# Regrouping the expert tiles of a fused transformer block around its last attention step

### Which function is being tuned?

```python
x = x + tanh(g_xattn[1]) * cross_attention(layernorm(x), ctx, ctx)      # 16 heads of 8
xf = layernorm(x).reshape(2048, 128)
gates = xf @ gate_w + gate_b
scores, idx = top_k(gates, 2)
g = softmax(scores)                       # over the two
Wte = zeros(2048, 8).at[rows, idx].add(g)
for e in range(8):
    h = gelu(xf @ w1[e] + b1[e])
    acc += Wte[:, e, None] * (h @ w2[e] + b2[e])
x = x + tanh(g_ffn[1]) * acc
```

### What was edited?

- Four groups of tiles in place of three: tiles 0 to 2 need batches 0 to 4, tiles 3 and 4 batch 5, tiles 5 and 6 batch 6, the rest batch 7. The weight and row buffers have memory of their own, so their loads no longer wait for the end of attention.
- The fourth norm of batches 6 and 7 is done by VectorE (`late_norm`); GpSimd gives only the rstd and, for batch 7, sorts batch 6 first.
- Five result buffers (`YB`) in place of three, seven of row numbers in place of four.
- In the last step, batch 6 is placed at slot 2 and not 5, tile 1 is copied at slot 5 and not 12, and tile 0's first layer runs in two halves at slots 4 and 6 instead of after slot 10. Tile 1's first layer, the turn of tile 2 and tile 0's output come in at slot 10.
- Batch 7's gates are multiplied after tile 2's first layer.

```diff
@@ -41,8 +41,9 @@
...
 WB = 4
-PHASES = ((0, 5), (5, 2), (7, NT - 7))
-KNOWN = (BATCH - 3, BATCH - 2, BATCH - 1)
+YB = 5
+PHASES = ((0, 3), (3, 2), (5, 2), (7, NT - 7))
+KNOWN = (BATCH - 4, BATCH - 3, BATCH - 2, BATCH - 1)
 BT = BLK // P
...
@@ -281,20 +282,20 @@
...
         nmax = [sb(f"nmax{i}", [P, 2, 2, 2, QUADS], scope=c) for i in range(2)]
+        soft = sb("soft", [P, 4, TILES], scope=c)
+        weight = sb("weight", [P, TILES, 2], scope=c)
+        spare = [sb(f"spare{i}", [P, 2], scope=c) for i in range(2)]
+        to_row = [sb(f"to_row{i}", [P, 2], U32, c) for i in range(YB + 2)]
+        wbuf = [sb(f"wbuf{i}", [P, PACK], scope=c) for i in range(WB)]
+        xg = [sb(f"xg{i}", [P, 2, ROW], scope=c) for i in range(4)]
         c.close()
...
         d = ctx
-        soft = sb("soft", [P, 4, TILES], scope=d)
-        weight = sb("weight", [P, TILES, 2], scope=d)
-        spare = [sb(f"spare{i}", [P, 2], scope=d) for i in range(2)]
-        to_row = [sb(f"to_row{i}", [P, 2], U32, d) for i in range(4)]
-        wbuf = [sb(f"wbuf{i}", [P, PACK], scope=d) for i in range(WB)]
-        xg = [sb(f"xg{i}", [P, 2, ROW], scope=d) for i in range(4)]
         xg_t = [sb(f"xg_t{i}", [P, SLOT], scope=d) for i in range(2)]
         hid = [sb(f"hid{i}", [P, HC, SLOT], scope=d) for i in range(2)]
-        yout = [sb(f"yout{i}", [P, SLOT], scope=d) for i in range(3)]
+        yout = [sb(f"yout{i}", [P, SLOT], scope=d) for i in range(YB)]
         y_in = [sb(f"y_in{i}", [P, BT, 2, DM], scope=d) for i in range(NBLK)]
...
@@ -434,20 +435,23 @@
...
-            sp.wait_ge(sem("attended"), 4 * BATCH)
+            first = PHASES[1][0]
             sp.wait_ge(sem("tiles_set"), 2)
-            for n in range(WB):
+            for n in range(first):
                 load_weights(n)
-            for i in range(2):
-                sp.wait_ge(sem(f"rows_sorted{i}"), 64 * 3)
-            for n in range(4):
+            sp.wait_ge(sem("rows_sorted0"), 64 * 3)
+            sp.wait_ge(sem("rows_sorted1"), 64 * 2)
+            for n in range(first):
                 load_rows(n)
-            for n in range(4, NT):
+            for n in range(first, NT):
                 if n == PHASES[1][0]:
                     sp.wait_ge(sem("tiles_set"), 4)
-                    sp.wait_ge(sem("rows_sorted2"), 64)
+                    sp.wait_ge(sem("rows_sorted1"), 64 * 3)
                 if n == PHASES[2][0]:
                     sp.wait_ge(sem("tiles_set"), 6)
+                    sp.wait_ge(sem("rows_sorted2"), 64)
+                if n == PHASES[3][0]:
+                    sp.wait_ge(sem("tiles_set"), 8)
                     sp.wait_ge(sem("rows_sorted3"), 64)
...
@@ -455,8 +459,8 @@
...
-            for i in range(3):
-                sp.wait_ge(sem(f"y_out{i}"), 32 * ((NT - 1 - i) // 3 + 1))
+            for i in range(YB):
+                sp.wait_ge(sem(f"y_out{i}"), 32 * ((NT - 1 - i) // YB + 1))
             load_sums(0)
...
@@ -581,6 +585,12 @@
...
+                if b.n >= BATCH - 2:
+                    pool.wait_ge(sem(f"rows_sorted{(b.n - 3) % 2}"), 64 * ((b.n - 3) // 2 + 1))
+                    pool.tensor_copy(token_row[b.n % 3][:, :, :, DM], row_no[:, 2 * b.n:2 * b.n + 2, :])\
+                        .then_inc(sem("rows_named"), 1)
+                    rstd_of(b.n + (LN4 + 1), mv[b.par], var_eps[b.par], rstd[b.par], 2)
+                    return
...
@@ -601,7 +611,10 @@
...
                 pool.wait_ge(sem("placed"), b + 1)
-                pool.wait_ge(sem("rows_named"), 2 * b + 2)
+                late = max(0, b - (BATCH - 3))
+                pool.wait_ge(sem("rows_named"), 2 * b + 2 - late)
+                if late:
+                    pool.wait_ge(sem("xn4_copied"), late)
                 pool.wait_ge(sem("xn4_ready"), b + 1)
...
@@ -648,8 +661,10 @@
...
                     choose(pool, n - 2)
+                if n == BATCH:
+                    sort_rows(n - 2)
                 fourth_norm(Step(0, n - 1, BATCH))
-                if n >= 2:
+                if 2 <= n < BATCH:
                     sort_rows(n - 2)
...
@@ -658,9 +673,9 @@
...
                     pool.indirect_dma_start(
-                        out=y_rows[:, :], out_offset=bass.IndirectOffsetOnAxis(ap=to_row[n % 4][:, i:i + 1], axis=0),
-                        in_=yout[n % 3][:, i * P:(i + 1) * P], in_offset=None)\
-                        .then_inc(sem(f"y_out{n % 3}"), 16)
+                        out=y_rows[:, :], out_offset=bass.IndirectOffsetOnAxis(ap=to_row[n % (YB + 2)][:, i:i + 1], axis=0),
+                        in_=yout[n % YB][:, i * P:(i + 1) * P], in_offset=None)\
+                        .then_inc(sem(f"y_out{n % YB}"), 16)
...
@@ -823,8 +838,10 @@
...
                         act.activation(gelu_first[:, :], eps[:, 0:1], ACT.Gelu)
+                    if is_step(s, BATCH) and k == 5:
+                        gelu_tile(0)
                     if is_step(s, BATCH) and k == 15:
-                        gelu_tile(0)
+                        gelu_tile(1)
                     if o.valid and k == 16:
...
@@ -852,7 +869,7 @@
...
             unrolled(step_c, BATCH)
-            for n in range(1, NT):
+            for n in range(2, NT):
                 gelu_tile(n)
...
@@ -860,8 +877,8 @@
...
-            for i in range(3):
-                act.wait_ge(sem(f"y_out{i}"), 32 * ((NT - 1 - i) // 3 + 1))
+            for i in range(YB):
+                act.wait_ge(sem(f"y_out{i}"), 32 * ((NT - 1 - i) // YB + 1))
             load_sums(1)
...
@@ -1203,7 +1220,7 @@
...
                     if is_step(s, BATCH) and k == 0:
-                        add_gate_bias(BATCH - 2, bank[0][:, 0:16])
+                        add_gate_bias(BATCH - 2, bank[5][:, 0:16])
                         top_two(BATCH - 2)
...
@@ -1218,7 +1235,7 @@
...
                     if is_step(s, BATCH) and k == 5:
-                        find_place(BATCH - 2, bank[1])
+                        take_tokens(1)
                     if o.valid and k == 8:
...
@@ -1229,22 +1246,39 @@
...
                         variances_of(o.n + (LN4 + 1), o.par, 2)
+                        if is_step(o, BATCH - 2) or is_step(o, BATCH - 1):
+                            late_norm(o.n)
                     if s.valid and s.n >= 2 and k == 3:
...
                         find_place(s.n - 2, bank[7])
+                    if is_step(s, BATCH - 1) and k == 6:
+                        begin_tiles(0)
                     if is_step(s, BATCH - 1) and k == 14:
-                        begin_tiles(0)
+                        begin_tiles(1)
+                    if is_step(s, BATCH) and k == 2:
+                        take_tokens(0)
+                        find_place(BATCH - 2, bank[5][:, 16:40])
                     if is_step(s, BATCH) and k == 12:
-                        take_tokens(0)
-                        take_tokens(1)
-                        begin_tiles(1)
+                        take_tokens(2)
+                        weigh(0)
+                        begin_tiles(2)
                     if m.valid and k == 9:
...
                         maximum(k - QUERY_LAG)
+
+            def late_norm(b):
+
+                late = b - (BATCH - 3)
+                dve.wait_ge(sem("rstd_done"), b + (LN4 + 1))
+                dve.wait_ge(sem("rows_named"), 2 * b + 2 - late)
+                for k, ready in ((0, "xn4_ready"), (1, "xn4_copied")):
+                    for i in range(2):
+                        ins = norm(token_row[b % 3][:, i, k, 0:DM], x[:, b * SEQ + i * P:b * SEQ + (i + 1) * P], b % 2, i)
+                    ins.then_inc(sem(ready), 1)
...
@@ -1316,7 +1350,7 @@
...
                 dve.wait_ge(sem("moe_set"), MOE_SET)
-                dve.tensor_scalar(whole[:, 0, :], count[:, phase, :], exact if phase == 2 else -exact, 1.0 / SLOT,
+                dve.tensor_scalar(whole[:, 0, :], count[:, phase, :], exact if phase == len(PHASES) - 1 else -exact, 1.0 / SLOT,
                                   ALU.add, ALU.mult).then_inc(sem("v_step"), 1)
...
@@ -1367,19 +1401,19 @@
...
                    .then_inc(sem("named"), 1)
-                if n >= 4:
-                    dve.wait_ge(sem(f"y_out{(n - 4) % 3}"), 32 * ((n - 4) // 3 + 1))
+                if n >= YB + 2:
+                    dve.wait_ge(sem(f"y_out{(n - YB - 2) % YB}"), 32 * ((n - YB - 2) // YB + 1))
                 dve.wait_ge(sem("named"), 2 * n + 1)
-                dve.scalar_tensor_tensor(to_row[n % 4][:, :], names, -1.0, spare[n % 2][:, :], ALU.add, ALU.add)\
+                dve.scalar_tensor_tensor(to_row[n % (YB + 2)][:, :], names, -1.0, spare[n % 2][:, :], ALU.add, ALU.add)\
                    .then_inc(sem("named"), 1)
...
                 dve.wait_ge(sem(f"w_landed{n % WB}"), 16 * (n // WB + 1))
-                if n >= 3:
-                    dve.wait_ge(sem(f"y_out{n % 3}"), 32 * (n // 3))
-                dve.tensor_tensor(yout[n % 3][:, :].rearrange("p (i d) -> p i d", d=DM),
+                if n >= YB:
```

(66 more changed lines are left out.)

### Where does the old version spend its time?

One profiled execution on the slowest core, in us unless ns is written; L12 is line 12 of the kernel. 1 busy time (PEld: TensorE's weight loads), 2 busy tenths in 40 slices (PEclk: granted clock), 3 DMA queues, 4 the chain that ended last, 5 costly groups with the idle time before them and its releaser, 6 DMA issues.

```text
span 407.2 us, 7400 instructions
## 1 busy us (share of the span) xinstructions
PE 305.2 (75%) x2316; PEld 248.8 (61%) x2317; DVE 265.4 (65%) x878; ACT 198.0 (49%) x395; POOL 162.5 (40%) x289
## 2 busy tenths in 40 slices
PE   1468885261476899999999999986498899999500
PEld 1357773210434687787877787664398899999500
DVE  5657887498984978978979797855274223232135
ACT  1136664454923767666666666664143345445300
POOL 4251112450463301216272634534627555445532
PEclk9869998586558899999999999999599999999955
DMA  7436563554010110101110111005536778785172
GB/s 197 151 129 236 224 242 50 70 93 99 1 39 2 24 35 21 26 21 51 32 47 21 49 24 44 15 15 164 187 95 191 233 233 228 239 247 170 44 231 79
DMA packets 30618, 43.76 MB, mean 107 GB/s; under 512 B 5075, under 2 KB 24086, under 8 KB 30198
## 3 DMA queue, kind: packets, MB, share of 16 engines
q1 hardware_dynamic: 25798, 35.71, 30.5%
q0 software_dynamic: 3008, 6.23, 4.8%
q10 hardware_dynamic: 1776, 1.38, 1.1%
HBM read 21.99 MB, written 15.01 MB: 91 GB/s over the span
## 4 chain that ended last, share of the span: by engine, by line
PE 55%; DVE 12%; DMA 10%; issue 10%; POOL 8%; ACT 2%; DVEq 0%; SPq 0%; POOLq 0%
PE bank L1422 50%; DMA k_all<-k_hi 4%; POOL sorted_rows L609 2%; DVE nmax L1175 2%; POOL k_all L315 2%; DMA y_in<-y_rows 2%; DMA y_rows<-yout,to_row 2%; DVE x L1393 2%; POOL y_rows L660 1%; DVE xn L922 1%; DMA xg<-sorted_rows 1%; DMA sorted_rows<-token_row,place 1%; PE bank L1670 1%; PE bank L1737 1%; PE bank L1448 1%
## 5 line engine op out<-in xcount | busy, mean ns | idle before, releaser
L840 ACT ACTIVATE probs<-bank 128x512 f32<-128x512 f32 x128 | 71.0, 596 | 44.1 <-PE bank L1422 43.6
L1175 DVE TENSOR_REDUCE nmax<-bank 128x2 f32<-128x512 f32 x128 | 81.8, 678 | 5.0 <-PE bank L1422 4.2
L851 ACT ACTIVATE hid<-bank,wbuf 128x256 f32<-128x256 f32 x92 | 39.6, 475 | 53.7 <-PE bank L1422 53.7
L660 POOL DMA_INDIRECT y_rows<-yout,to_row x46 | 44.1, 959 | 40.1 <-DVE yout L1382 32.2
L1422 PE MATMUL bank<-q_st,k_quad 128*128 128x256 f32 x256 | 55.9, 308 | 0.8 <-ACT probs L840 0.7
L1422 PE MATMUL bank<-k_quad,q_st 128*128 128x256 f32 x256 | 53.6, 295 | 2.0 <-DVE nmax L1175 0.8
L1422 PE MATMUL bank<-xg_t,wbuf 128*128 128x256 f32 x184 | 45.3, 391 | 2.4 <-issue 1.8
L1422 PE MATMUL bank<-wbuf,hid 128*128 128x128 f32 x368 | 45.1, 276 | 1.5 <-DVE yout L1382 1.5
L1422 PEld LDWEIGHTS bank<-q_st,k_quad 128*128 128x128 f32 x256 | 38.6, 192 | 11.9 <-ACT probs L840 11.2
L1422 PEld LDWEIGHTS bank<-wbuf,hid 128*128 128x128 f32 x368 | 43.0, 192 | 2.0 <-DVE yout L1382 2.0
L1422 PEld LDWEIGHTS bank<-k_quad,q_st 128*128 128x128 f32 x256 | 40.5, 197 | 4.4 <-DVE nmax L1175 2.6
(11 more groups left out here) (237 smaller groups left out, 584.7 us busy)
## 6 DMA issues: line engine op xcount, KB each, us to landing
wbuf<-in_moe_pack SPq DMA_DIRECT2D x23, 578.0 KB, 4.1
sorted_rows<-zeros SPq DMA_DIRECT2D x15, 572.0 KB, 4.1
k_quad<-k_all SPq DMA_DIRECT2D x64, 48.0 KB
xg<-sorted_rows SPq DMA_DIRECT2D x23, 132.0 KB, 3.5
ctx_in<-in_ctx SPq DMA_DIRECT2D x8, 128.0 KB, 2.7
x<-in_x SPq DMA_DIRECT2D x4, 256.0 KB, 4.5
k_all<-k_hi SPq DMA_DIRECT2D x16, 64.0 KB
k_all<-k_lo SPq DMA_DIRECT2D x16, 64.0 KB
```

Source lines behind the costliest of these rows:

```text
L660: pool.indirect_dma_start(out=y_rows[:, :], out_offset=bass.IndirectOffsetOnAxis(ap=to_row[n % 4][:, i:i + 1], axis=0), in_=yout[n % 3][:, ...
L840: act.activation(probs[quad % 2][:, j, :, :], bank[2 + j % 2][:, :] .rearrange("p (r s) -> p r s", r=2), ACT.Exp, scale=SC1)\
L851: act.activation(hid[n % 2][:, ch, :], bank[ch][:, 0:SLOT], ACT.Gelu, bias=wbuf[n % WB][:, B1P + ch:B1P + ch + 1]).then_inc(sem("gelued"), 1)
L1175: dve.tensor_reduce(nmax[m.par][:, gp, qt, :, j], bank[QUERY_BANKS[u % 3]][:, :].rearrange("p (r s) -> p r s", r=2), AX.X, ALU.max, negate ...
```

### What were the times without the change?

| | before |
|---|---|
| median of 3 runs | 408.89 us (407.64 to 410.03) |
| profiled execution | 408.98 us, span 407.2 us |
| mean granted TensorE clock | 0.886 |
| TensorE busy | 305.2 us (75%) |
| VectorE busy | 265.4 us (65%) |
| ScalarE busy | 198.0 us (49%) |
| GpSimd busy | 162.5 us (40%) |
| moved by DMA | 43.76 MB |

### What was predicted before the run?

TensorE, never idle at 3.74 us per tile from 319 to 380 us, sets the end. Returns of 4.3, 1.4, 0.9 and 1.0 us, together 7.6, less 1.7 and 0.5, net 5.4 us: 403.5 us, between 400.3 and 407.5 us.

### What happened to the run time?

The kernel now needs 0.95% less time.

The kernel takes 406.68 us (403.39 to 407.96, 20 runs) where the one before takes 410.07 us (407.28 to 413.70, 20 runs). The ratio is 0.9905, 95% interval 0.9878 to 0.9931: about 3.9 us less, between 2.8 and 5.0 us. The forecast was 5.4 us less: 403.5 us, counted from the 408.89 us that the kernel before took in its first three runs.

A forecast was written before the change was run, and what follows sets the result against it.

The forecast's parts named there:

- what is gained before the steady stretch of 3.74 us per tile arrives in full at the end: From 319 us to 380 us TensorE never idles and the others keep up, so earlier savings reach the end in full.
- tile 0's rows would be there in time, 4.3 us returned: Between 285 and 290 us TensorE waits 4.28 us for tile 0's rows; loading during the last attention step returns 4.3 us.
- 2.2 us of costs: Estimated delays around the end of attention: 1.7 us before batch 6's gates, 0.5 us before tile 2's copy.
- the low clock would go, 1.4 us in tile 0's first layer and 0.9 us in batch 7's projection: At 285 to 290 us the granted clock is 0.50; filling gaps returns 1.4 us in the first layer, 0.9 us in projection.
- group arithmetic would delay batch 6's gates by 1.7 us: On VectorE, one more group's arithmetic, about 3.1 us, and the late norms come ahead of batch 6's gates: 1.7 us delay.
- GpSimd's sort of batch 6 would hold batch 7's rstd, 0.5 us: GpSimd sorts batch 6 (about 4.9 us) before batch 7's rstd; VectorE waits for it before copying tile 2: 0.5 us.
- five result buffers return 1.0 us: Five result buffers remove the wait for a free buffer, 1.0 us.
- The rival, VectorE's order: Posed after the result, no chance given: the shortfall is group arithmetic ahead of batch 7's gates and tile 4's copy.

### Why was the forecast right on the direction and 1.5 us too large?

**The main cause of the gain is the early load of the first group of tiles.** The first three tiles need only batches 0 to 4, so their weights and rows load during the last attention step. With those loads alone put off until attention ended, TensorE stood 9.19 us before tile 0 and the kernel took 413.41 us, where the changed one takes 406.68 us and the one before 410.07 us. By the traces, 2.70 us of the gain come in the stretch from the last gate matmul of the attention loop (batch 6's) to tile 3's first layer, and 1.28 us from tile 4 to tile 7, where more buffers of row numbers end a wait. What the three-tile group and the norm on VectorE are worth by themselves was not tested.

**That what is gained before the steady stretch of 3.74 us per tile arrives in full at the end: right.** From tile 7's first layer to the end it is 86.26 us before and 86.18 us after.

**That tile 0's rows would be there in time, 4.3 us returned: this is the step that failed.** The wait went from 4.28 to 3.04 us. VectorE knows the places of the first group at 273.6 us; SyncE's queue then issues three weight loads of 578 KB, about 1.2 us apart, and tile 0's row load only at 278.06 us, which lands 5.5 us later, at 283.6 us. A trace of the kernel before had a part of the pattern: tile 0's rows, issued behind four weight loads, took 4.68 us to land. Their issue at 284.68 us, though, was held by the sort of batch 5, which landed at 283.9 us. I moved the whole pattern earlier in my head and did not place the row load in it. The Trainium skill says (DMA: Bandwidth & Descriptors, section Two DMAs through the same engine are not ordered) that descriptors in one queue of one engine start in order; by that rule, small rows stand behind large weights. The trace agrees: with each row load issued ahead of the weight load of its tile, rows went out at 275.66 us, landed in 2.3 us, and TensorE did not wait at 281.57 us. That kernel took 403.06 us. That this is nearly the 403.5 us of the forecast is in part luck, since the forecast had booked 2.2 us of costs that did not come where it put them, and the clock moves such a sum by over 1 us.

**That the low clock would go, 1.4 us in tile 0's first layer and 0.9 us in batch 7's projection: not so in the profiled run, and in part by chance.** The 3.04 us hole comes ahead of the projection, and the granted clock is 0.50 from 285 to 290 us. Tile 0's first layer takes 2.04 and 1.91 us for its halves, 3.95 us against 3.37 us before, and the projection 1.54 us against 1.97 us, so of 2.3 us nothing came back net. In a second trace of the same instructions, from the changed kernel with three result buffers, the halves took 2.05 and 1.27 us and the projection 1.06 us, behind the same hole. When the clock came back differed, and that was worth 1.3 us. The Trainium skill says (TensorE: Matmul & The Clock Gate, section What's actually happening) that "the default state is throttled, and activity releases the throttle". The trace agrees: the engine is busy 4.24 us of 5 at 0.50 after the hole, and 0.81 and 1.00 are granted in the next two windows. Nor is the wait for rows the only thing that lowers the clock: with the rows issued first and no wait for them, TensorE was busy 3.18 us from 280 to 285 us, and 0.50 was granted from 286 to 288 us.

**That TensorE's order puts batch 7 behind the wait: not in the forecast.** The turn of tile 0 stands ahead of the turn of batch 7's sums, so the residual of batch 7 begins 12.4 us after batch 6's gate matmul, against 7.1 us before. With tile 0 put back behind the projection it began 6.9 us after it, but tile 3 was reached no sooner, 22.61 us after that matmul against 22.36 us (21.08 us in the second trace): TensorE had as much left to do behind it.

**That group arithmetic would delay batch 6's gates by 1.7 us: wrong, the cost came in another place.** VectorE adds batch 6's gate bias 0.75 us after the gate matmul begins, against 0.72 us before, and from batch 5's gate matmul to batch 6's it is 15.44 us against 15.42 us. In the last full step VectorE has no maxima to reduce, and the arithmetic of two groups fits in its idle time. But the arithmetic of the third group now stands ahead of batch 7's gates, and TensorE idles 1.26 us around batch 7's ranks, where it did not idle before.

**That GpSimd's sort of batch 6 would hold batch 7's rstd, 0.5 us: wrong.** The sort ends at 291.76 us and the variances come at 293.75 us; GpSimd stood idle for 1.86 us before them.

**Together,** I forecast 6.6 us less 2.2 us, that is 4.4 us, up to the rhythm of the tiles, and 2.70 us were measured. TensorE's idle time in that stretch went from 8.25 to 5.11 us. The wait for rows gave 1.24 us. Four short waits around batch 6's ranks and batch 7's projection, 2.79 us together, are gone from view, filled by tile 0's matmuls or covered by the hole; the forecast had put no number on them. Waits for VectorE's copies gave 0.4 us, and the ranks of batch 7 took 1.26 us. Busy time rose by 0.44 us at the lower clock. Too much was booked as returned, a gain and a cost were left out, and costs were booked that were not there. The errors partly cancelled; that the range held the time is in part luck.

**That five result buffers return 1.0 us: the size was near, the buffer was the wrong one.** From tile 4's first layer to tile 7's it went from 12.56 to 11.28 us, 1.28 us. TensorE waits for VectorE's result copy, but that copy had only queued up behind VectorE's write of row numbers, which waited up to 3.63 us for the scatter of four tiles earlier. The change raised the buffers of row numbers from four to seven as well. With five of them alone, in the kernel before, the distance was 11.28 us; with the changed kernel cut to three result buffers and five of row numbers it was 11.28 us too.

**The rival, VectorE's order, holds a part of the shortfall.** The kernel fell 1.7 us short of the forecast up to tile 3. TensorE waits 0.97 us before batch 7's ranks for VectorE, which is at group arithmetic, and 0.29 us behind them; neither wait was there before the change, and both stay when the rows are issued first. The 1.16 us before tile 4's first layer are no part of it: they were 1.20 us before the change. Moving that arithmetic was not tried, so what it would return in time is open.

### What carries over to other kernels?

When loads are moved ahead of the stage that uses them, write down the issue time of each in its queue: the small transfer that the first instruction waits for goes out first, and the large ones behind it. Before work is slotted into the gaps of a chain, ask whether its input is sure to be there, because an engine that waits for it in program order holds the chain too. And when an engine waits for a copy, look at what the copying engine itself waited for just before: the short buffer may belong to the instruction ahead. Before a difference of about 1 us between two traces is read as a cause, split it into idle and busy time and look at a second trace of the same work.

### What did the runs show of the hardware that I had not expected?

- A hole of 3.04 us on TensorE was followed by half clock although the engine worked without long gaps: 0.50 was granted from 285 to 290 us and 0.81 from 290 to 295 us. In a second trace with the same hole and the same instructions behind it, the mean granted clock from batch 6's gate matmul to tile 3's first layer was 0.84 and not 0.77, and tile 3 was reached 1.3 us sooner, with the same idle time.
- Taking the wait away, by issuing the rows first, brought tile 3 forward by 3.7 us: 2.08 us of idle time, and 1.60 us of busy time at a higher mean clock (0.91 against 0.77). Against the second trace the busy part was 0.3 us.
- The time from the issue of a result scatter to its landing is not steady: the scatter that a write of row numbers waits for was issued 5.15 us after tile 4's first layer in one trace and 5.13 us after it in another, and the write could start 10.08 and 8.99 us after it. The two kernels differ in the number of result buffers alone, so whether this is chance or comes with them is open.
